# A decoder layer on one core: the opening of the cross-attention regrouped over four engines, and the probabilities copied by two queues

### What is the reference?

```python
x = x + attn(layernorm(x), Wq, bq, ...)          # self-attention over 64 groups of 16 heads, with a time bias
x = x + xattn(layernorm(x), ctx_1024, ctx_1024, mask, wq, bq, ...)   # cross-attention to ctx_1024
x = x + ffn(layernorm(x), Wg, W1, W2)            # 8 experts, each takes its 1024 most probable tokens
...
def _L0_xattn_ref(query, key, value, mask, wq, bq, wk, bk, wv, bv, wo, bo):
    q, k, v = query @ wq.T + bq, key @ wk.T + bk, value @ wv.T + bv
    ...
    attn = softmax(where(mask == 0, -1e9, q k^T / sqrt(8)))
    return (attn v) @ wo.T + bo
...
probs = softmax(xt @ Wg)
_, top_idx = top_k(probs.T, cap)                 # cap = 1024 of 8192 tokens for each expert
```

### Which lines change?

On TensorE the output product of unit 0 (`project_y(0, job)`) stands in front of the second early projection, that of unit 1 in front of the turning of the first normalised tiles, and the fourth early projection is split into its keys and its values, the latter behind the queries. ScalarE expands all four groups of keys of unit 0 and does so right after copying them; GpSimd no longer has a part in that. GpSimd copies the context of unit 1 ahead of the first reciprocal root, normalises tiles 0 and 1 of unit 0 while VectorE normalises 2 and 3, and copies the context of unit 2 and biases its x before the normalisation of unit 1. VectorE's list is put in the order of the new products. In the routing, the eight copies of the probabilities are issued alternately by SyncE and ScalarE.

```diff
@@ -415,10 +415,11 @@
 
             def cross_unit(su, u):
                 f, fu, i, z = su + 1, 1 - u, su + 2, su - 2
-                if live(i, UNITS):
+                if live(i, UNITS) and not (known(i) and i == 2):
                     move_ctx(i)
                     wait_apart(pool, x_loaded[u], loads_done(su, 1))
                     nc.gpsimd.tensor_tensor(xin[:, u, :, :], xin[:, u, :, :], bo_tiles(0), ALU.add).then_inc(x_biased, 1)
+                if live(i, UNITS):
                     normalize_x(i, u)
                     nc.gpsimd.tensor_tensor(x_of(m, i), xin[:, u, :, :], bo_tiles(1), ALU.add).then_inc(x1_biased, 1)
                 if live(z, UNITS):
@@ -445,14 +446,20 @@
             if cross:
                 move_ctx(0)
                 bias_x(0, 0)
-                spread_k(0, 0)
+                move_ctx(1)
                 pool.wait_ge(moments_ready, UT)
                 nc.gpsimd.tensor_scalar(veps[:, :], moments[:, :, 1], EPS, None, ALU.add).then_inc(rstd0_ready, 1)
                 pool.wait_ge(rstd0_ready, 1)
                 nc.gpsimd.tensor_tensor(rstd[:, :], veps[:, :], m.minus_half[:, :], ALU.pow).then_inc(rstd0_ready, 1)
-                move_ctx(1)
+                pool.wait_ge(rstd0_ready, 2)
+                for t in (0, 1):
+                    nc.gpsimd.tensor_scalar(xn[:, t, :], xin[:, 0, t, :], moments[:, t, 0:1], rstd[:, t:t + 1], ALU.subtract, ALU.mult)\
+                        .then_inc(xn_ready, 1)
                 bias_x(1, 1)
                 bias_x1(0, 0)
+                move_ctx(2)
+                wait_apart(pool, x_loaded[0], 32)
+                nc.gpsimd.tensor_tensor(xin[:, 0, :, :], xin[:, 0, :, :], bo_tiles(0), ALU.add).then_inc(x_biased, 1)
                 normalize_x(1, 1)
                 bias_x1(1, 1)
             else:
@@ -665,15 +672,26 @@
                         pe.wait_ge(xt_copied, f + 1)
                         project_k(f, fu, n)
 
+            def early_bank(f, jj):
+
+                return sc[(f - 1) % 2][:, jj, :, :, :].rearrange("p g b k -> p (g b k)")
+
+            def project_early_k(f):
+
+                wait(pe, k_copied, f - 1 if f > 2 else 0)
+                nc.tensor.matmul(early_bank(f, 0), wk, keys_in(f, 0), start=True, stop=True).then_inc(k_done, 1)
+
+            def project_early_v(f):
+
+                wait(pe, v_kept, f - 2)
+                for t in range(UT):
+                    last = nc.tensor.matmul(early_bank(f, 1)[:, P * t:P * t + P], keys_in(f, 0)[:, P * t:P * t + P], wv, start=True, stop=True)
+                last.then_inc(v_done, 1)
+
             def project_early(f):
 
-                banks = [sc[(f - 1) % 2][:, jj, :, :, :].rearrange("p g b k -> p (g b k)") for jj in range(2)]
-                wait(pe, k_copied, f - 1 if f > 2 else 0)
-                wait(pe, v_kept, f - 2)
-                nc.tensor.matmul(banks[0], wk, keys_in(f, 0), start=True, stop=True).then_inc(k_done, 1)
-                for t in range(UT):
-                    last = nc.tensor.matmul(banks[1][:, P * t:P * t + P], keys_in(f, 0)[:, P * t:P * t + P], wv, start=True, stop=True)
-                last.then_inc(v_done, 1)
+                project_early_k(f)
+                project_early_v(f)
 
             def project_y(i, out):
 
@@ -687,17 +705,18 @@
                 project_k(0, 0, 0)
                 project_v(0, 0)
                 project_early(1)
-                project_early(2)
                 pe.wait_ge(v_ready, 2)
                 project_y(0, job)
+                project_early(2)
                 project_early(3)
-                project_early(4)
+                project_y(1, pv[:, :, :].rearrange("p g n -> p (g n)"))
                 pe.wait_ge(k_copied, 1)
                 pe.wait_ge(xn_ready, UT)
                 turn_tiles(turned_bank(0), xn, xt_ready)
-                project_y(1, pv[:, :, :].rearrange("p g n -> p (g n)"))
+                project_early_k(4)
                 pe.wait_ge(x1_ready, 1)
                 project_q(0)
+                project_early_v(4)
             if not cross:
                 pe.wait_ge(begin.first_loaded, 16 * 3)
                 pe.wait_ge(begin.weights_loaded, 16 * 3)
@@ -710,6 +729,9 @@
                 if expanded_early(f):
                     wait(act, scores_ready, UB // 2 * (f - 1))
                 for g in groups:
+                    if cross and known(f) and f == 0 and g in POOL_GROUPS:
+                        nc.scalar.activation(m.kx[:, fu, :, g, :], kt[:, :].rearrange("p (b k) -> p b k", b=UB), ACT.Identity,
+                                             bias=m.bkg[:, n_att, g:g + 1], scale=m.gmask[:, g:g + 1]).then_inc(k_ready_by_pool, 1)
                     if g not in POOL_GROUPS:
                         nc.scalar.activation(m.kx[:, fu, :, g, :], keys_of(f).rearrange("p (b k) -> p b k", b=UB), ACT.Identity,
                                              bias=m.bkg[:, n_att, g:g + 1], scale=m.gmask[:, g:g + 1]).then_inc(k_ready, 1)
@@ -812,13 +834,13 @@
             if cross:
                 turn_context(act, 0, (2, 3), first_by_act)
                 copy_k(0)
+                spread_k(0, 0, range(G))
                 copy_early(1)
                 copy_early(2)
-                spread_k(0, 0, range(G))
                 copy_early(3)
-                copy_early(4)
                 copy_x(0)
                 spread_q(0, 0, (0, 1))
+                copy_early(4)
             if not cross:
                 begin.prepare_gate(act)
                 act.wait_ge(begin.biases, 3)
@@ -961,7 +983,7 @@
 
                 dve.wait_ge(moments_ready, UT)
                 dve.wait_ge(rstd0_ready, 2)
-                for t in range(UT):
+                for t in (2, 3):
                     nc.vector.tensor_scalar(xn[:, t, :], xin[:, 0, t, :], moments[:, t, 0:1], rstd[:, t:t + 1], ALU.subtract, ALU.mult)\
                         .then_inc(xn_ready, 1)
 
@@ -980,15 +1002,15 @@
                     .then_inc(laid, 1)
                 spread_v(0, 0)
                 keep_v(1)
-                keep_v(2)
                 add_y(0, job[:, :])
                 measure_first(0)
+                keep_v(2)
+                normalize_first()
                 keep_v(3)
-                normalize_first()
+                add_y(1, pv[:, :, :].rearrange("p g n -> p (g n)"))
+                measure_first(1)
+                spread_first_q()
                 keep_v(4)
-                add_y(1, pv[:, :, :].rearrange("p g n -> p (g n)"))
-                spread_first_q()
-                measure_first(1)
             else:
                 dve.wait_ge(x_loaded[0], 16)
                 measure(0, xin[:, 0, :, :], stats, moments, stats_ready, moments_ready)
@@ -1086,6 +1108,11 @@
         carryt = s.sb("carryt", [P, TILES, E])
         block = stack.enter_context(nc.Block())
 
+        def move_probs(eng, experts):
+
+            for e in experts:
+                eng.dma_start(prx[16 * e:16 * e + 16, :], pr[:, e, :]).then_inc(probs_moved, 16)
+
         @block.sync
         def _(sp):
             sp.dma_start(same[:, :], a["same_expert"]).then_inc(tables, 16)
@@ -1094,8 +1121,7 @@
             sp.dma_start(levels[:, :], a["threshold_levels"].partition_broadcast(P)).then_inc(tables, 16)
 
             sp.wait_ge(probs_done, 1)
-            for e in range(E):
-                sp.dma_start(prx[16 * e:16 * e + 16, :], pr[:, e, :]).then_inc(probs_moved, 16)
+            move_probs(sp, range(0, E, 2))
             sp.dma_start(w1[:, :, :], a["w1"]).then_inc(w_loaded, 16)
             sp.dma_start(w2[:, :, :, :], a["w2"]).then_inc(w_loaded, 16)
             sp.wait_ge(tables, 16 * 4)
@@ -1189,6 +1215,8 @@
         def _(act):
             act.wait_ge(shifted_logits, 1)
             nc.scalar.activation(lg[:, :, :], lg[:, :, :], ACT.Exp).then_inc(exp_ready, 1)
+            act.wait_ge(probs_done, 1)
+            move_probs(act, range(1, E, 2))
 
             for i in range(ROUNDS):
                 act.wait_ge(third_found, i + 1)
```

### Where does the old version spend its time?

The page is one execution under the profiler, slowest core; times in us unless marked ns, Lnnn a source line. Parts: engine busy times, 40 slices in busy tenths (PEclk is TensorE's granted clock), DMA queues, the critical chain, the costliest instruction groups (busy, mean ns, idle before and its releaser), DMA issues. The chain is left out here.

```text
span 1028.4 us, 20846 instructions
## 1 busy us (share of the span) xinstructions
PE 790.5 (77%) x6660; PEld 595.7 (58%) x6692; DVE 706.6 (69%) x1596; ACT 469.7 (46%) x896; POOL 420.9 (41%) x660
## 2 busy tenths in 40 slices
PE   4999999999999767999999999999510000019994
PEld 2677667666767545777777777777410000009884
DVE  4788788888878555788888888877358850007773
ACT  3655565556555324665666666675211100004441
POOL 5321231122120255555555444532212137756775
PEclk9999999999999968999999999999755555559997
DMA  4800000000000364000001000000020001123331
GB/s 133 199 22 11 10 10 20 10 10 20 1 1 1 62 95 80 22 12 22 21 20 41 20 20 20 10 1 2 1 98 0 0 21 53 53 68 86 103 101 41
DMA packets 49575, 39.17 MB, mean 38 GB/s; under 512 B 7779, under 2 KB 42981, under 8 KB 49265
## 3 DMA queue, kind: packets, MB, share of 16 engines
q1 hardware_dynamic: 44912, 29.83, 12.1%
q0 software_dynamic: 4320, 8.53, 2.5%
q10 hardware_dynamic: 288, 0.13, 0.1%
HBM read 20.69 MB, written 13.78 MB: 34 GB/s over the span
## 5 line engine op out<-in xcount | busy, mean ns | idle before, releaser
L899 DVE TENSOR_REDUCE self_mx<-self_sc 128x16 f32<-128x1024 f32 x64 | 78.4, 1225 | 31.6 <-PE self_sc L497 31.1
L373 POOL TENSOR_SCALAR kx<-self_kt,gmask,bkg 128x512 f32<-128x512 f32 x32 | 24.4, 772 | 173.6 <-ACT self_kt L742 173.6
L1166 PE MATMUL bank<-consts,e_xn 128*128 128x128 f32 x71 | 20.7, 292 | 93.9 <-DVE e_xn L1333 93.9
L790 ACT ACTIVATE cross_pts<-cross_pt 128x512 f32<-128x512 f32 x128 | 69.1, 590 | 48.8 <-PE cross_pt L512 48.7
L790 ACT ACTIVATE self_pts<-self_pt 128x512 f32<-128x512 f32 x128 | 69.0, 591 | 42.7 <-PE self_pt L512 42.3
L1333 DVE TENSOR_SCALAR e_xn<-row 128x128 f32<-128x128 f32 x71 | 26.0, 367 | 87.3 <-DMA row<-sorted_rows 86.7
L899 DVE TENSOR_REDUCE cross_mx<-cross_sc 128x16 f32<-128x1024 f32 x64 | 78.4, 1225 | 9.6 <-PE cross_sc L497 5.5
L1126 POOL DMA_INDIRECT out_dram<-orow,row x71 | 70.0, 986 | 32.2 <-DVE orow L1340 17.9
L906 DVE TENSOR_TENSOR self_sh<-self_sc,self_mx 128x1024 f32<-128x1024 f32 x64 | 78.4, 1225 | 6.9
L906 DVE TENSOR_TENSOR cross_sh<-cross_sc,cross_mx 128x1024 f32<-128x1024 f32 x64 | 78.2, 1223 | 4.7
L1121 POOL DMA_INDIRECT sorted_rows<-rows,slots x64 | 62.0, 969 | 47.4 <-DVE slots L1320 28.2
(11 more groups left out here) (232 smaller groups left out, 1959.5 us busy)
## 6 DMA issues: line engine op xcount, KB each, us to landing
sorted_rows<-pad SPq DMA_DIRECT2D x1, 4686.0 KB, 23.0
row<-sorted_rows SPq DMA_DIRECT2D x71, 66.0 KB, 1.9
self_xin<-x_tiles_dram SPq DMA_DIRECT2D x16, 256.0 KB, 2.8
cross_xin<-x_rows_dram SPq DMA_DIRECT2D x16, 256.0 KB, 2.8
ctxt<-ctx SPq DMA_DIRECT2D x62, 64.0 KB, 2.4
cross_ct<-ctx_turned_dram SPq DMA_DIRECT2D x11, 256.0 KB, 2.5
w<-w_dram SPq DMA_DIRECT2D x2, 1024.0 KB, 6.2
early<-ctx_turned_dram SPq DMA_DIRECT2D x5, 256.0 KB, 7.2
```

What stands on the lines that cost most here:

```text
L373: nc.gpsimd.tensor_scalar(m.kx[:, fu, :, g, :], keys_of(f).rearrange("p (b k) -> p b k", b=UB), m.gmask[:, g:g + 1], m.bkg[:, n_att, g:g + ...
L790: nc.scalar.activation(pts[:, c % 2, jj, :, :], pt[:, jj, :, :], ACT.Exp).then_inc(exp_ready, 1)
L899: nc.vector.tensor_reduce(mx[:, c % 2, :], scores_of(c), AX.X, ALU.max).then_inc(max_ready, 1)
L1166: nc.tensor.transpose(px[n % 2], xn[:, n % 2, :], m.ident[:, :]).then_inc(xt_ready, 1)
```

### How fast was the old version?

| what | us |
|---|---|
| time of three executions, median | 1029.75 (1028.71 to 1030.11) |
| the profiled execution | 1030.21 |
| its span | 1028.4 |
| TensorE busy | 790.5 (77%) |
| VectorE busy | 706.6 (69%) |
| ScalarE busy | 469.7 (46%) |
| GpSimd busy | 420.9 (41%) |
| first score matrix product of the cross-attention begins (line 497) | 369.07 |
| four tiles of one unit normalised by GpSimd (line 364) | 1.75 |
| TensorE busy in 355 to 362, granted clock 0.94 of full speed | 3.90 of 7.00 |
| TensorE busy in 362 to 369, granted clock 0.50 | 4.81 of 7.00 |
| TensorE busy in 395 to 405, granted clock 0.68 | 4.41 of 10.00 |
| TensorE busy in 415 to 437, granted clock 1.00 | 21.00 of 22.00 |

### Faster or slower?

The edit hardly moved the run time (-0.23%).

The change makes the kernel faster by a quarter of a per cent: 1027.39 us (1025.70 to 1028.49) against 1030.11 us (1028.71 to 1030.49) for the kernel before in the same comparison, a ratio of 0.9977 with a 95% interval of 0.9967 to 0.9987. The 2.72 us lie just beyond the 0.2% that the forecast asked for, and the interval reaches to both sides of that bound. The profiled execution spans 1025.5 us (before: 1028.4).

A forecast was written before the change was run, and what follows sets the result against it. The prediction took unit 3's x load, queued on SyncE behind unit 2's load and 48 context copies, to hold back the opening's gain. 1029.75 - 0.75 (opening) - 2.5 (routing) = 1026.5 us, 8 times in 10 between 1024.3 and 1028.3.

The forecast's parts named there:

- the term that failed: Opening of the cross-attention: load of unit 2's x released 0.7 to 0.9 us earlier, 0.75 us reaching the end.
- The copies: Routing: eight probability copies issued by two queues, last issue 2.6 us earlier; 2.5 us saved, reaching the end through serial search.
- The opening's gain and where it goes: Cross-attention: first scores some 5 us, second unit some 8 us earlier, nearly all given back waiting for unit 3's x.
- The way to a slower end: Unit 1's context lands late, load released 1.5 us later, two queues save nothing: 1031.3 us; slower at all 0.04.

### Why the prediction held in its sum and failed in one of its terms

The forecast was 1026.5 us (1024.3 to 1028.3), a fall of 3.25 us: 2.5 from the routing and 0.75 from the opening of the cross-attention. Measured were 1027.39 us and a fall of 2.72 us. The sum came near because the term that failed is small beside the range, and the medians of the copies gave 0.3 us more than their term; that part is luck. The main cause of the measured outcome is the second, small part of the diff: eight copies of the routing probabilities, issued by two queues instead of one. With that part alone the kernel took 1027.17 us against 1029.97; with the opening of the cross-attention alone it took 1029.96, against the same 1029.97.

The copies. I had 2.5 us, from the 5.18 us in which one queue issued all eight and the 3.28 us that VectorE waited for the last. The profile shows 2.39 us less from the first issue to VectorE's first use, and a wait of 0.88 us that remains. This term was right. The Trainium skill ("DMA: Bandwidth & Descriptors", "Issuing engines are not separate DMA queues") says that starting DMAs on several engines saves only the time the sequencers take to start them, which is usually small relative to the DMA itself. The trace agrees on what is saved: the issuing got 2.33 us shorter (5.18 to 2.85). On its size this case differs: eight starts took 5.18 us, and one such copy lands about 2.1 us after its issue.

The opening's gain and where it goes. I said that the engines would be ready several microseconds earlier and that this would be given back, because the x of unit 3, which VectorE's add in the second unit takes, is loaded behind 48 context copies on SyncE's queue. That was right, and shown: VectorE's idle time ahead of that add rose from 7.77 to 14.45 us in the change, and when that load was issued behind 16 copies instead of 48, the idle time vanished, the changed kernel fell by 15.1 us to 1012.27, and the old one by 9.75 us to 1020.22. The opening is thus worth some 5.5 us by these medians, after 2.4 for the copies, and 7.83 us at the second unit's add and 7.90 at the routing by one pair of profiles, once the queue does not hide it. I had put the second unit at 8 us earlier, and the first scores at 5; these came 3.7 us earlier, counted from the first context copy on SyncE's queue, where the stage starts (363.64 less 345.62, against 369.07 less 347.31). A part of the 3.7 goes with TensorE's clock in that one profile of the old opening: its granted clock was 0.50 in 362 to 369, and in the profile with the copies alone, whose opening is the same, it was 1.00 there and the first scores came 19.45 us after the start instead of 21.76.

The step that failed is the 0.75 us that should have come through the queue. I had the load of unit 2, which stands ahead of the 48 copies, released 0.7 to 0.9 us earlier: the first residual add 1.2 us earlier, and behind the reciprocal root of the variance two normalised tiles of 0.9 us, a bias and a copy of 1.26 us each. Counted from the stage's first context copy, the release came after 15.20 us in the changed kernel and 14.89 with the opening alone, against 14.83 before: no earlier. With the load of unit 3 moved, the same openings gave 15.18 and 14.83, and the old one 14.68 with the copies alone. One reading and two sizes were off.

- I had the release set by GpSimd's copy of x, which ended at 361.77 in the kernel before. The load needs four normalised tiles as well, and it left at 362.14, 0.03 us after VectorE's last tile (362.11). In the changed kernel GpSimd's copy is the later one: it ended at 360.73, the load left at 360.82. So the path through GpSimd, which the change made longer, became the one that counts.
- The root came 0.55 to 0.85 us earlier, not 1.2 (9.87 and 9.57 us after the start, 10.42 before). In the kernel after, the residual add waited for the product, 7.58 us after the start where it was 8.13; TensorE's granted clock was 0.50 there up to 351.0, 5.4 us after the start, while with the opening alone it was 0.98 from 350.3 on, 3.5 us after. With the opening alone the add came after 6.57 us, but the context of unit 1, which GpSimd now copies ahead of the root, was awaited for 2.08 us and ended at 355.96, just before the addition that precedes the root, at 356.05.
- GpSimd's two tiles took 1.65 us, not 0.9. I had halved the 1.75 us of another group of four. They now stand in front of the copy that releases the load, so from the root to the release it takes 5.33 us instead of 4.41. With the tiles given back to VectorE it took 4.41 again, and with GpSimd's copy of x put ahead of its bias of unit 1's x 4.09.

So 0.55 to 0.85 us won and 0.92 us lost, which is nothing or slightly less than nothing. The kernel with the copy of x put first had a median of 1026.26 us, in the direction of what I had forecast for the change itself, but its interval does not part it from the kernel after. What stays open is the remaining 0.3 to 0.4 us between the copies' 2.4 us in the trace and the 2.7 to 2.8 us of the medians: the stage in front of the change begins at 345.62 to 347.53 us in these profiles without a change in its code, and a difference of that size is not to be told from it.

The way to a slower end that I had named, the context of unit 1 landing late, did occur in small: with the opening alone GpSimd waited 2.08 us for it, and the root came 0.7 us later than the residual add would have let it. The copies still brought their gain.

### What carries over to other kernels?

Before work is moved in an opening, look one unit further: a load that stands in program order behind many others on one issuing queue sets when the next stage can begin, and everything made ready earlier turns into idle time in front of it. Ask of every reordering what it does to the instruction that releases such a queue, not only to the instruction that one wants earlier; here work taken over by GpSimd stood in front of that release. And compare two profiles from the start of the stage, not from the start of the program.

### What did the runs show of the hardware?

Issuing set the pace of small copies here: the 48 context copies of 64 KB left SyncE's queue at one in 0.66 to 0.68 us (31.87 us before, 32.46 after), and the eight copies of 32 KB, half the size, at one in 0.65 us. The landing of one takes longer, 2.1 to 2.4 us by the medians of the kernel before, but the landings overlap.

VectorE's normalised tiles were slow beside GpSimd's adds. In the kernel before, VectorE's four took 0.33 to 1.31 us each (3.24 in all) while GpSimd ran a copy and two adds of 1.26 us; in the changed kernel, beside GpSimd's tiles, VectorE's two took 0.34 us each. The Trainium skill ("SBUF — State Buffer", "Who interferes with whom") says that VectorE shares its second pair of ports with GpSimd, that a VectorE instruction which uses both pairs, as `tensor_scalar` can, and one of GpSimd exclude each other, and that the engine which issues first holds the shared pair for its whole instruction while the other stops. VectorE's 1.31 us beside an add of 1.26 agrees with that. GpSimd's two tiles took 0.79 and 0.87 us, while its tiles in later units take 0.45 us; here no run parts a wait for VectorE from their own form, which subtracts where the later ones add.
